# A dynamic convolution and a wavelet mixing layer: TL copies, RP parts, bias sums and the first bank of an image moved in the engines' programs

**Profile.** One profiled execution on the slowest core, in us unless ns is written; L12 is line 12 of the kernel. 1 busy time (PEld: TensorE's weight loads), 2 busy tenths in 40 slices (PEclk: granted clock), 3 DMA queues, 4 the chain that ended last, 5 costly groups with the idle time before them and its releaser, 6 DMA issues.

```text
span 3766.1 us, 142835 instructions
## 1 busy us (share of the span) xinstructions
PE 3462.6 (92%) x59253; PEld 3035.1 (81%) x59253; DVE 2649.3 (70%) x4421; ACT 2044.6 (54%) x3740; POOL 1569.9 (42%) x1420
## 2 busy tenths in 40 slices
PE   3999998989999999999999999999898999999998
PEld 3788887878878789787888878888788887878877
DVE  4776767767677676777767677676776767767676
ACT  2564646546365563655636556464664646546365
POOL 3443434344343443435435344343434434344343
PEclk9999999999999999999999999999999999999999
DMA  6033231322314123231332303323042231422314
GB/s 140 22 93 76 69 89 28 95 60 69 96 33 95 47 69 100 50 90 31 78 91 66 79 26 88 81 69 83 22 97 70 69 90 30 97 54 69 96 41 98
DMA packets 330612, 267.83 MB, mean 71 GB/s; under 512 B 266080, under 2 KB 297712, under 8 KB 329968
## 3 DMA queue, kind: packets, MB, share of 16 engines
q1 hardware_dynamic: 329968, 258.61, 28.1%
HBM read 123.54 MB, written 51.38 MB: 46 GB/s over the span
## 4 chain that ended last, share of the span: by engine, by line
issue 32%; PE 31%; POOL 22%; SPq 7%; DVE 3%; ACT 2%; DMA 1%; POOLq 1%; DVEq 0%; ACTq 0%
POOL R L1231 13%; PE PS L395 10%; PE PS L401 7%; POOL TL L1250 5%; PE PS L514 4%; POOL RP L1241 4%; SPq L293 3%; SPq L285 3%; PE PS L537 3%; PE PS L500 2%; PE PS L509 1%; DMA xc<-in_x 1%; SPq L307 1%; ACT zr L741 1%; DVE R L851 1%
## 5 line engine op out<-in xcount | busy, mean ns | idle before, releaser
L1231 POOL TENSOR_TENSOR R<-zr,R 128x672 f16<-128x672 f32 x416 | 607.7, 1461 | 646.9 <-DVE R L1022 646.9
L741 ACT ACTIVATE zr<-PS,b1s 128x448 f32<-128x448 f32 (+1 forms) x896 | 435.9, 538 | 269.8 <-POOL R L1231 213.7
L395 PE MATMUL PS<-w,xs 128*128 128x192 f16 (+2 forms) x6750 | 500.6, 234 | 65.7 <-DVE bank_sum L1004 47.6
L1235 POOL TENSOR_TENSOR xring<-xc,xring 128x896 f16<-128x896 f32 x112 | 205.8, 1837 | 802.4 <-ACT xring L773 802.4
L395 PEld LDWEIGHTS PS<-w,xs 128*128 128x128 f16 x6750 | 481.9, 100 | 71.8 <-DVE bank_sum L1004 51.6
L1015 DVE SCALAR_TENSOR_TENSOR zr<-PS,scol,zr 128x672 f16<-128x672 f32 x448 | 408.3, 914 | 161.7 <-ACT zr L733 160.6
L453 PE MATMUL PS<-zr,m1w 64*128 64x336 f16 x5376 | 473.1, 308 | 19.7 <-ACT zr L741 17.8
L477 PEld LDWEIGHTS PS<-m2w,R 128*128 128x128 f16 x5376 | 308.0, 99 | 199.0 <-issue 107.1
L477 PE MATMUL PS<-m2w,R 128*128 128x128 f16 x5376 | 401.3, 222 | 70.7 <-POOL R L1231 38.0
L851 DVE TENSOR_TENSOR Y<-PS,Y 128x512 f16<-128x512 f32 (+1 forms) x896 | 456.3, 550 | 9.8 <-ACT Y L749 9.8
L716 ACT CAST x<-PS 112x512 f16<-112x512 f32 x224 | 131.4, 586 | 602.2 <-PE PS L401 602.2
(11 more groups left out here) (133 smaller groups left out, 7848.1 us busy)
## 6 DMA issues: line engine op xcount, KB each, us to landing
xc<-in_x SPq DMA_DIRECT2D x452, 224.0 KB, 3.6
xs<-xring SPq DMA_DIRECT2D x476, 114.0 KB, 3.3
out<-O SPq DMA_DIRECT2D x256, 196.0 KB, 2.6
xp<-xring SPq DMA_DIRECT2D x476, 57.0 KB, 2.5
zr<-in_cw SPq DMA_DIRECT2D x17, 864.0 KB, 4.5
Y<-in_x SPq DMA_DIRECT2D x14, 224.0 KB, 5.5
cw_last<-in_cw SPq DMA_DIRECT2D x1, 288.0 KB, 3.0
xc<-in_m1raw SPq DMA_DIRECT2D x1, 256.0 KB, 2.8
```

Source lines behind the costliest of these rows:

```text
L395: mm(PS[:, 6 + slot, lo * C:(hi + 1) * C], xsw[:, bass.ds((kk * ROWS + row) * WP + dx, LW)], w16[:, w0:w0 + (hi - lo + 1) * C], start=(row ...
L741: ins = nc.scalar.activation(rt[:, :, :, :].rearrange("p (j q) b i -> p q j (b i)", j=JG)[:, :, :, c0:c1], PS[:, 2:4, 0:JG * RW].rearrange ...
L1231: v.tensor_tensor(bands(slot, 1), rt[:, :, :, :], bands(slot, 0), ALU.subtract).then_inc(S["r_lo"], 1)
```

**Starting point.**

| | before |
|---|---|
| time, median of 3 runs (lowest to highest) | 3763.84 us (3762.21 to 3767.58) |
| the profiled execution's own time | 3767.89 us |
| its span | 3766.1 us |
| mean granted TensorE clock | 0.986 |
| TensorE (PE) busy, matmuls | 3462.6 us, 92% |
| VectorE (DVE) busy | 2649.3 us, 70% |
| ScalarE (ACT) busy | 2044.6 us, 54% |
| GpSimd (POOL) busy | 1569.9 us, 42% |

**Reference program.**

```python
# x: (16, 64, 112, 112) float32; _gn: group norm, 32 groups of 2 channels
x = x + _L0_conv_ref(_gn(x), conv_w, att_w1, att_w2)
#   aw = softmax(relu(mean(x) @ att_w1.T) @ att_w2.T)      four experts, one weight each per image
#   3x3 convolution of 64 to 64 channels with the experts' kernels, summed by aw
x = x + _L1_conv_ref(_gn(x), w1, w2, b1, b2)
#   _dtcwt_fwd: 13- and 19-tap filters along W and H, six complex bands and a low band
#   _svt: two complex 16x16 block layers over channels (relu after the first)
#   _dtcwt_inv: the inverse filters of the mixed bands and the low band
```

**Patch.** Six things move; the arithmetic is the same. (1) GpSimd copies one part of TL a step in steps 3 to 10, where it copied two a step in steps 2 to 5. (2) The four parts of RP are made at steps 4, 7, 10 and 12, where they were made at 2, 3, 7 and 11; TensorE waits for each part where it reads it. (3) TensorE issues the bias sums ahead of row step 0, and VectorE does what hangs on them (bias, columns, next image's moments) ahead of the first `z_lo`. (4) ScalarE and VectorE empty bank 0 of the next image ahead of their loop's end, and for the first image ahead of the loop. (5) The first two statistics loads are issued one store earlier, ahead of the last `stack_pairs`. (6) GpSimd's copy is split in `low_part`.

```diff
--- before.py
+++ after.py
@@ -230,6 +230,7 @@
         Y_BANKS, Y_FIRST = ((4, 7), (5, 6)), 3
         Z_BANKS, Z_SECOND = 0, 6
         SPLIT = NE // 2
+        RP_STEPS, TL_FIRST = (4, 7, 10, 12), 3
         XS_CHUNKS = (NCH - NCH // 2, NCH // 2)
 
         def y_banks(g):
@@ -309,9 +310,9 @@
 
                 store(0)
                 for e in range(1, NE):
-                    if p == 1 and e == NE - 1:
+                    store(e)
+                    if p == 1 and e == NE - 2:
                         first_loads_of(later, nn + 1)
-                    store(e)
                     q = p * SPLIT + (e - 1) // 2
                     if q >= NCH:
                         continue
@@ -494,6 +495,9 @@
                 if e >= 2:
                     pe.wait_ge(S["i_hi"], u * NE + e - 1)
                     pe.wait_ge(S["i_lo"], u * NE + e - 1)
+                if e % (NE // NR) == 0:
+                    pe.wait_ge(S["rp_hi"], u * NR + e // (NE // NR) + 1)
+                    pe.wait_ge(S["rp_lo"], u * NR + e // (NE // NR) + 1)
                 for c in range(EG):
                     a, ch = 224 * (c % 2), e * EG + c
                     for n, (dpart, f) in enumerate(HI_LO):
@@ -552,10 +556,10 @@
             def mixing(u, p, sums, early, between, small_read):
 
                 if p == 0:
+                    sums()
                     pe.wait_ge(S["t_hi"], (u + 1) * NS1)
                     row_step(u, 0, lo_wait=(u + 1) * NS1)
                 row_step(u, 1, banks=Z_SECOND)
-                sums()
                 mix1(u, p, 0, 0, False)
                 row_step(u, 2, 1)
                 mix1(u, p, 1, 1, True)
@@ -575,8 +579,6 @@
                 straight(4, NG, step)
                 mix1(u, p, NG - 1, 1, True)
 
-                pe.wait_ge(S["rp_hi"], (u + 1) * NR)
-                pe.wait_ge(S["rp_lo"], (u + 1) * NR)
                 pe.wait_ge(S["tl_done"], (u + 1) * NTL)
                 rows_low(u, 0)
                 mix2(u, p, NG - 2, 0)
@@ -780,17 +782,12 @@
                     biased()
                 r_full(u, p, 0, False)
 
-                def step(g, o, t, banks=None, first=False):
-                    z_hi(u, p, g, o % 2)
+                for g in range(2, NG):
+                    z_hi(u, p, g, g % 2)
                     r_full(u, p, g - 1)
-                    y_hi(u, g - 2, banks or Y_BANKS[o % 2])
-                    if first:
-                        rp_hi(u, 0)
-                    if o == 2:
-                        rp_hi(u, t + 1)
-                for o in range(4):
-                    step(2 + o, o, 0, y_banks(o), o == 0)
-                pairs(2, NG, step, unroll=4, skip=1)
+                    y_hi(u, g - 2, y_banks(g - 2))
+                    if g - 1 in RP_STEPS:
+                        rp_hi(u, RP_STEPS.index(g - 1))
                 r_full(u, p, NG - 1)
                 y_hi(u, NG - 2, y_banks(NG - 2))
                 y_hi(u, NG - 1, y_banks(NG - 1))
@@ -827,8 +824,8 @@
                 if q == 1:
                     expo(0)
             act.wait_ge(S["consts_in"], 16 * len(late_loads))
+            conv(0, 0, 0, False)
             with act.Fori(0, B) as b:
-                conv(b, 0, 0, False)
                 conv(b, 1, 1, False)
                 pairs(2, NCONV - 2, lambda kk, o, t: conv(b, kk, o, True))
                 conv(b, NCONV - 2, 0, True)
@@ -841,6 +838,7 @@
                 inverse(u0, 0, b + 1, lambda: None)
                 mixing(u1, 1, None)
                 inverse(u1, 1, b + 1, lambda: expo(b + 1))
+                conv(b + 1, 0, 0, False)
 
 
         @block.vector
@@ -1057,25 +1055,21 @@
             def mixing(u, p, scales, between):
 
 
+                scales[0]()
                 if p == 0:
                     z_lo(u, p, 0, 0)
                 z_lo(u, p, 1, 1, Z_SECOND)
-                scales[0]()
                 r_hi(u, 0, 0, False)
-                def step(g, o, t, banks=None, reuse=True):
-                    z_lo(u, p, g, o % 2)
-                    if not reuse:
+                for g in range(2, NG):
+                    z_lo(u, p, g, g % 2)
+                    r_hi(u, g - 1, (g - 1) % 2, g > 2)
+                    y_lo(u, g - 2, y_banks(g - 2))
+                    if g == 2:
                         scales[1]()
-                        rp_full(u, p, 0, False)
-                    r_hi(u, g - 1, (o + 1) % 2, reuse)
-                    y_lo(u, g - 2, banks or Y_BANKS[o % 2])
-                    if o == 1:
-                        rp_full(u, p, t + 1)
-                for o in range(4):
-                    step(2 + o, o, 0, y_banks(o), o > 0)
-                    if o == 1:
+                    if g == 3:
                         between()
-                pairs(2, NG, step, unroll=4, skip=1)
+                    if g in RP_STEPS:
+                        rp_full(u, p, RP_STEPS.index(g), g > RP_STEPS[0])
                 r_hi(u, NG - 1, 1)
                 dve.wait_ge(S["r_hi"], (u + 1) * NG)
                 tt(bands(1, 1), rt[:, :, :, :], bands(1, 0), ALU.subtract).then_inc(S["r_lo"], 1)
@@ -1151,12 +1145,14 @@
                 v.bn_stats(bst[:, g, :], x0[:, g * (CK // 2):(g + 1) * (CK // 2)]).then_inc(S["bst_done"], 1)
             dve.wait_ge(S["stats_in"], 16 * len(stat_loads))
             setup_attention(chain("a_chain", A_LINKS, 0))
+            conv(0, 0, 0)
             with dve.Fori(0, B) as b:
                 u0, u1, nn = b * UNITS, b * UNITS + 1, b + 1
                 v.tensor_scalar(m0d[:], k["diag"][0:C, :], GM[0:C, :], None, ALU.mult).then_inc(S["m0_diag"], 1)
 
                 def bank(kk, o, t):
-                    conv(b, kk, o % 2)
+                    if kk:
+                        conv(b, kk, o % 2)
                     measure(nn, kk, o // 2, o % 2, t + 1)
                 pairs(0, NCONV - 2, bank, unroll=4)
                 conv(b, NCONV - 2, 0)
@@ -1201,6 +1197,7 @@
                 for _ in steps[0]:
                     pass
                 link.last()
+                conv(nn, 0, 0)
 
 
         @block.gpsimd
@@ -1241,15 +1238,19 @@
                 v.tensor_tensor(RP[:, 1, o, :].rearrange("p g h -> p (g h)"), lt[:].rearrange("p g h -> p (g h)"),
                                 RP[:, 0, o, :].rearrange("p g h -> p (g h)"), ALU.subtract).then_inc(S["rp_lo"], 1)
 
-            def low_copy(u, n):
+            def low_part(u, n, part):
 
                 pool.wait_ge(S["t_lo"], u * NS1 + (n + 1) * (TLC // 2))
                 pool.nop(nofuse=True)
                 cs = slice(n * TLC, n * TLC + TLC)
-                for part in range(2):
-                    ins = v.tensor_copy(TL[:, part, cs, :].rearrange("p c (v q) -> p c v q", q=2),
-                                        T[:, part, 0, :, cs, :].rearrange("p v c q -> p c v q"))
-                ins.then_inc(S["tl_done"], 1)
+                ins = v.tensor_copy(TL[:, part, cs, :].rearrange("p c (v q) -> p c v q", q=2),
+                                    T[:, part, 0, :, cs, :].rearrange("p v c q -> p c v q"))
+                if part:
+                    ins.then_inc(S["tl_done"], 1)
+
+            def low_copy(u, n):
+                low_part(u, n, 0)
+                low_part(u, n, 1)
 
             def ring_chunk(nn, q):
                 ring_lo(nn, q, q % 2, xc[:, (q + 1) % 2, :])
@@ -1264,18 +1265,14 @@
             def mixing(u, p, after):
                 r_lo(u, 0, 0)
 
-                def step(g, o, t, first=False):
-                    r_lo(u, g - 1, (o + 1) % 2)
-                    if first:
-                        rp_lo(u, 0)
-                    if o == 2:
-                        rp_lo(u, t + 1)
-                for o in range(4):
-                    step(2 + o, o, 0, o == 0)
-                    if p == 0:
-                        low_copy(u, o)
-                after()
-                pairs(2, NG, step, unroll=4, skip=1)
+                for g in range(2, NG):
+                    r_lo(u, g - 1, (g - 1) % 2)
+                    if g - 1 in RP_STEPS:
+                        rp_lo(u, RP_STEPS.index(g - 1))
+                    if p == 0 and TL_FIRST <= g < TL_FIRST + 2 * NTL:
+                        low_part(u, (g - TL_FIRST) // 2, (g - TL_FIRST) % 2)
+                    if g == 5:
+                        after()
 
             v.memset(xs[:, 0, :], 0.0)
             v.memset(xsw[:, (H + 1) * WP:], 0.0)
```

**After the run.** Change in run time: -2.6%.

The kernel takes 3667.01 us (median of 4 runs, 3666.17 to 3667.42) against 3765.71 us (4 runs) before: a ratio of 0.9738, with a 95% interval of 0.9721 to 0.9755, or 98.7 us less. The forecast was 3694 us in a range of 3662 to 3732.

The account below looks back on a forecast made before the run. The prediction took TensorE, busy for 92% of the span, to bound the kernel; 28 us (seams) + 35 us (first unit's mixing) + 7 us (clock) = 70 us off 3763.84 gave 3694 us, range 3662 to 3732 us.

Parts of the forecast that it names:

- TensorE bounds the kernel, so its waits are what can be won: Whole kernel: TensorE is busy for 92% of the span, so only its own waits can be won.
- The seam: 28 us: Between two images: waits for bank 0's column sum and a late statistics load; 12 seams of 2.84 us, counted as 28 us.
- The first unit's mixing: 35 us: GpSimd's paired TL copies delay VectorE, then TensorE, ending in a 1.66 us wait for Z; 2.2 us an image, 35 over 16.
- Some clock comes back: 7 us: TensorE's clock, mean 0.986: shorter idle stretches should bring some of it back, 7 us as an estimate.
- TensorE should lose little to the new places of TL and RP: Mixing: with one copy a step and RP later, GpSimd has 2.4 us of work in most steps; TensorE loses little.
- The bias sums: 0.84 us leave the path, and moments ahead of Z take back about half a microsecond: First unit's mixing: bias sums leave a path costing 0.84 us; moments ahead of the first Z delay it about half a microsecond.
- The strongest way to a slower kernel: Mixing, both units: overfull GpSimd steps make R subtractions half a microsecond late, eating the seams' 28 us; near 3785 us; slower 0.03.

**Why the forecast held, and where its sizes were off.**

The main cause of the measured 98.7 us is that TensorE waits less in the first unit's mixing: that stage gives 61 of the 103 us by which the traced spans differ. Most of it is GpSimd's copies of the low band (TL), one a step instead of two: with them alone put back the kernel takes 3705.1 us, 38 us more, and with the parts of the low band's weights (RP) put back too 3719.0 us, 52 us more. The bias sums are the other 9 us of the stage. Next is the seam between two images, 33 us by the traces. Point by point:

- *TensorE bounds the kernel, so its waits are what can be won.* It held. TensorE is busy for 94% of the shorter span, and of the 103 us 77 are time in which it was not busy.

- *The seam: 28 us.* It came to 33 us, at 12 of 15 seams, as said; TensorE's waits for a bank's sum behind the first image fell from 31.7 to 6.1 us, which is 26 of the 33. The three seams at which TensorE turns its own loop last 53.8 us before and 54.1 us after; nothing was won there. The forecast named the bank's sum (2.04 us of waiting at the third bank) and the late load (0.80 us at the fourth), and added the two as if each could be won alone. They cannot. The convolution with its seam lasts 52.49 us with both old, 52.07 with only bank 0 late, 52.02 with only the loads late, and 49.68 with both changed. So each part without the other gives 0.4 to 0.5 us, and the pair gives 2.8. The reason is VectorE's order: loop turn, bank 0, first statistics, bank 1. Emptying bank 0 early only lets VectorE reach the load sooner, where it then stands for 3.84 us; loading early alone leaves bank 0 behind the turn, with TensorE waiting 2.04 us for it. In timed runs, the kernel with bank 0 late took 3690.1 us, 23 us more, and with the loads late 3704.2 us, 37 us more. (The loads were moved ahead of four stacking transfers and past no store, as the order of the program shows.)

- *The first unit's mixing: 35 us.* This is the step that was mis-sized. The two units' mixing came down by 61 and 6 us. The order of events in step 4 of the kernel before was as described: an R part late behind the TL copies, a Z part late on VectorE, a wait of 1.66 us on TensorE. But the forecast counted 2.2 us an image and the traces show 3.8 in the first unit. Two things were missing. The first: step 4 lost 2.66 us, as the row steps of groups 4 and 5 started 5.77 us apart against 3.11 us in the kernel after, since a wait of 0.62 us for R stands in front of the 1.66. The second: the loss went on behind step 4. Steps 5 to 8 took 14.9 to 15.4 us in the kernel before, by the image, and 13.8 us after. In the kernel before, steps 4 to 8 of image 2 (length, TensorE busy, matmuls, granted clock, then the DMA engines' share and GB/s):

```profile
598.17:603.93 5.76, 3.40 (x62) 1.00 0.00 0
603.93:607.05 3.12, 3.12 (x60) 1.00 0.03 5
607.05:611.24 4.19, 3.29 (x66) 1.00 0.00 0
611.24:615.24 4.00, 3.30 (x67) 1.00 0.01 4
615.24:618.87 3.63, 3.22 (x65) 1.00 0.00 0
```

and of image 4:

```profile
1060.96:1066.73 5.77, 3.40 (x62) 0.95 0.01 3
1066.73:1072.30 5.57, 5.57 (x60) 0.50 0.00 0
1072.30:1075.71 3.41, 3.41 (x64) 0.90 0.02 5
1075.71:1078.83 3.12, 3.12 (x66) 1.00 0.00 0
1078.83:1082.12 3.29, 3.19 (x66) 1.00 0.02 5
```

In image 2 the clock stayed at full, and steps 6 and 7 lost 0.90 and 0.70 us to waits for R. In image 4 the same matmuls of step 5 ran at 1.2 GHz (0.50 of full speed) and took 5.57 us instead of 3.12; the waits of steps 6 and 7 did not come. (That the other engines caught up during the longer step 5 would explain it; no run shows it by itself.)

- *Some clock comes back: 7 us.* About that, as an estimate. Over the whole kernel the same 59253 matmuls are busy for 26.1 us less, with the mean clock at 0.996 instead of 0.986. But most of that is not a gain, as slow matmuls stand in the place of waits. In the kernel before the clock fell behind step 4 in 11 of 16 images, and the stage lasted 56.1 us in these and 55.8 in the other five: 3 us in all. It also fell at four of the twelve seams that are not turns of TensorE's loop, which lasted 53.5 us against 52.0 for the other eight: 6 us in all, some of which are longer waits. That gives 3 to 9 us, which are part of the mixing and seam figures, so most of the 29 us by which the forecast was short are waits in the first unit's mixing. The Trainium skill, "TensorE: Matmul & The Clock Gate", section "What's actually happening", says that a gate passes all or half of the clock's pulses, by how busy the engine has been; the trace agrees with its 0.50 and 1.00.

- *TensorE should lose little to the new places of TL and RP.* Mostly so. In the first unit four steps, with or just behind an RP part, have waits, of 0.48, 0.41, 0.20 and 0.41 us, 1.5 us in all; the kernel before had 0.1 to 1.1 us in the same steps. RP's move is still a gain of 11 to 14 us: with RP alone put back the kernel took 3677.9 us, and putting it back beside TL cost 13.9 us more than TL alone.

- *The bias sums: 0.84 us leave the path, and moments ahead of Z take back about half a microsecond.* Both held. The wait for ScalarE's R behind the bias went from 0.84 to 0.34 us and a wait of 0.56 us for the first Z part is new. With this part alone put back the kernel took 3676.1 us, 9 us more, since two more things were won: the wait for GpSimd's first R part fell from 0.73 to 0.27 us, and the sums themselves now fill time in which TensorE waited for T ahead of the first row filters (0.62 us, now 0.24).

- *The strongest way to a slower kernel: the R subtraction half a microsecond late in most steps of both units.* It did not happen, and the forecast gave no working for its 3785 us. TensorE's waits for GpSimd's R fell from 38.0 to 21.4 us in total, the longest from 0.9 to 0.5. It does happen where the TL copies stay in pairs: with them put back, one RP part, two copies and a power stood between two R subtractions, and TensorE waited 1.73 us.

What stays open: how many microseconds of each part are clock and how many are waits, as the 3 to 9 us above compare images of one traced execution and no run held the clock. With the late loads the four runs took 3694.9, 3707.4, 3701.0 and 3711.2 us at mean clocks of 0.995, 0.991, 0.992 and 0.989. So a part of its 37 us is clock that comes and goes with the run; the traced execution, the fastest, is 30 us behind the changed kernel. The seam with both parts late was not timed by itself in the changed kernel; its length is read from the kernel before. The runs with the loads and with the sums put back were timed beside a kernel before of 3761.3 us instead of 3765.7, so their excesses of 37 and 9 us may be 3 to 4 us too small. And of the 0.37 us an image that the second unit's mixing lost, no run with a part put back brought back more than 0.07.

**What to carry to other kernels.**

Where an engine off the critical path does side work between two links of a chain, give each step one small piece, and count the step's total on that engine against the bound engine's step: 1.46 us of R, two copies, an RP part and a power came to 5.0 us against 3.1. Two waits of one engine at one place may be in series behind each other: removing either alone gave 0.4 to 0.5 us a seam, both gave 2.8, so read what the engine would do next before adding or dismissing a part. And price a wait of the bound engine by following it through the steps behind it: here they lost another 1.1 us to waits where the clock stayed at full, and 1.6 us at most where it fell.

**What the runs showed of the hardware.**

The same waits do not always cost TensorE its clock, and the lower clock does not always cost time. In the kernel before TensorE idled for 2.3 us in step 4 of every image's first mixing. In six images the next step then ran at 0.50 throughout and took 5.57 us, in five it ran so in part and took 4.5 to 4.7 us, and in five it ran at full speed and took 3.12 us. The whole stage lasted 56.3, 55.9 and 55.8 us. With the TL copies alone put back the clock fell behind a wait of 1.73 us in three of 16 images, and there the stage was 1.0 us longer (55.25 against 54.24 us), where only one wait of 0.41 us stood behind it for the slow matmuls to fill.

Some instructions that take both inputs from SBUF are stretched on VectorE while GpSimd works. RP's multiplication took 0.70 us at best in the kernel before, 1.12 in all steps of the kernel after (1.11 to 1.14), and 1.87 in step 3 of the kernel before, beside GpSimd's R subtraction:

```profile
1062.72 1.87 DVE L851 TENSOR_TENSOR lt<-k_lowf,gst 112x448 f32<-112x448 f32 x1
1064.52 0.15 DVE L892 COPY sm<-PS 128x3 f32<-128x3 f32 x1
1064.70 0.73 DVE L893 SCALAR_TENSOR_TENSOR sm<-sm 128x1 f32<-128x1 f32 x1
```

That subtraction ran from 1062.66 to 1064.12 us, and the multiplication ended 0.47 us behind it. So it was with every one of the 128 multiplications of the kernel before and of the kernel after: whenever it started, it ended 0.48 us behind the end of GpSimd's subtraction. Where RP was put back, 16 of them had no GpSimd instruction beside them and took 0.62 us. The variance's second instruction, on 128x1 elements, took 0.71 to 0.75 us beside a TL copy in the kernel before, and 0.22 us for the first image, with GpSimd idle. The Trainium skill, "SBUF — State Buffer", section "SBUF: two separate sides", says that the two engines share one pair of ports as an exclusive lock, which a VectorE instruction with two SBUF inputs and a GpSimd instruction that reads SBUF contend for. The trace agrees: 0.73 us instead of 0.22, and a multiplication that ends a fixed time behind GpSimd's subtraction. What this was worth in the kernel's time no run isolated. By this, a GpSimd copy that is moved also moves the place where VectorE is slow.
